# Window attention with a depthwise convolution: a second buffer for the normalised row, the kernels merged on another engine, transfers cut and queued anew

### What is the reference?

```python
def ref(x, ...):                      # x: 32 x 256 x 56 x 56, f32
    shortcut = x
    x = (x - bn_mean) * bn_gamma / sqrt(bn_var + EPS) + bn_beta
    xw = windows(x)                   # 64 interleaved windows of 7 x 7 per image
    q, k = split(einsum('oc,bchw->bohw', w_qk, xw))       # 4 heads of 64
    v = einsum('oc,bchw->bohw', w_v, xw)
    attn = softmax(q @ k.T * scale)   # 49 x 49 in each window and head
    x_spa = attn @ v
    c3, c5, c7 = (depthwise(v, w) for w in (w_conv3, w_conv5, w_conv7))
    xc = x_spa * attn_w + c3 * c3_w + c5 * c5_w + c7 * c7_w + v
    return shortcut + einsum('oc,bchw->bohw', w_proj, unwindow(xc))
```

### What does the change do?

xf gets two buffers, used in turn by row, so ScalarE waits for the split of the row before the last. The merging of the depthwise kernels moves from VectorE to POOL, between the second split and the first normalisation of probabilities. In the opening the spread of k's first row is queued ahead of the projection's weights and the rest of the first image. A store is now of half the rows of one half of the channels (two of them in the stage after the rows, one each at the start of rows 1 and 2); a load is two pieces each in rows 3 to 6, not up to three in rows 3 to 5; both are queued ahead of that row's spread of k, not behind it, the loads with a wait for the attention. The warm-up has 20 transposes, not 15.

```diff
-    WARM_UP = 15
+    WARM_UP = 20
-        xf = sb("xf", [P, KC, ROW])
+        xf = sb("xf", [P, 2, KC, ROW])
-        LOADS_BY_ROW = {3: range(0, 3), 4: range(3, 6), 5: range(6, PIECES)}
+        LOAD_ROWS = range(3, 7)
+        HALF = N1 // 2
+        STORES = 2 * KC
 # SP
-            def store(n, pieces):
-                for c in pieces:
-                    sp.dma_start(piece(out_v[n], c), piece(xb[:, n % 2], c)).then_inc(stored, 16)
+            def store(n, kc, lo, hi):
+                sp.dma_start(rows_of(out_v[n][:, kc], lo, hi), rows_of(xb[:, n % 2, kc], lo, hi)).then_inc(stored, 16)
...
-            sp.dma_start(w_in[:, NQ + NV:], w_proj_t).then_inc(wp_loaded, 16)
-            for kc in range(KC):
-                sp.dma_start(rows_of(xb[:, 0, kc], 4, N1), rows_of(x_v[0][:, kc], 4, N1)).then_inc(x_loaded, 16)
             spread_k(0, 0)
-            half = PIECES // 2
+            sp.dma_start(w_in[:, NQ + NV:], w_proj_t).then_inc(wp_loaded, 16)
+            for kc in range(KC):
+                sp.dma_start(rows_of(xb[:, 0, kc], 4, N1), rows_of(x_v[0][:, kc], 4, N1)).then_inc(x_loaded, 16)
             for i in range(B):
                 for r in range(1, N1 + 1):
+                    if r <= 2:
+                        if i:
+                            sp.wait_ge(res_done, (i + 1) * R2)
+                            store(i - 1, r - 1, HALF, N1)
+                    elif i + 1 < B and r in LOAD_ROWS:
+                        sp.wait_ge(pv_done, i * R1 + r - 1)
+                        if r == LOAD_ROWS[0]:
+                            sp.wait_ge(stored, i * STORES * 16)
+                        n = PIECES // len(LOAD_ROWS)
+                        load(i + 1, range(n * (r - LOAD_ROWS[0]), n * (r - LOAD_ROWS[0] + 1)))
                     if r < N1 or i + 1 < B:
                         spread_k(i, r)
-                    if i and r <= 2:
-                        if r == 1:
-                            sp.wait_ge(res_done, (i + 1) * R2)
-                        store(i - 1, range((r - 1) * half, r * half))
-                    if i + 1 < B and r in LOADS_BY_ROW:
-                        if r == 3:
-                            sp.wait_ge(stored, i * PIECES * 16)
-                        load(i + 1, LOADS_BY_ROW[r])
+                if i + 1 < B:
+                    sp.wait_ge(res_done, (i + 1) * R2 + 2 * HALF)
+                    for kc in range(KC):
+                        store(i, kc, 0, HALF)
 # POOL
-                whole = xf[:].rearrange("p k (j t) -> p k j t", t=T)
+                whole = xf[:, r % 2].rearrange("p k (j t) -> p k j t", t=T)
+            def merge_taps():
+                steps = [3]
+                def then(ins):
+                    steps[0] += 1
+                    ins.then_inc(pool_chain, 1)
+                    pool.wait_ge(pool_chain, steps[0])
+                def weight(w, n):
+                    flat = w.rearrange("p o a b -> p o (a b)")
+                    then(nc.gpsimd.tensor_tensor(flat, flat, cw[:, n].unsqueeze(2).broadcast_to(list(flat.shape)),
+                                                 ALU.mult))
+                weight(w7, 0)
+                for n, (w, m) in enumerate(((w5, 5), (w3, 3))):
+                    weight(w, n + 1)
+                    o = (WS - m) // 2
+                    for ob in range(KC):
+                        mid = w7[:, ob, o:o + m, o:o + m]
+                        then(nc.gpsimd.tensor_tensor(mid, mid, w[:, ob], ALU.add))
+                one = w7[:, :, WS // 2, WS // 2]
+                nc.gpsimd.tensor_tensor(one, one, ones[:].broadcast_to([P, KC]), ALU.add).then_inc(weff_ready, 1)
             split_xn(0, 1)
             split_xn(0, 2)
+            pool.wait_ge(loads, 16 * 5)
+            merge_taps()
             normalise_p(0, 0)
 # ScalarE, normalise(i, r, halves)
-                if r:
-                    act.wait_ge(xn_lo, i * R1 + r)
+                if r >= 2:
+                    act.wait_ge(xn_lo, i * R1 + r - 1)
                 for kc in halves:
                     nc.scalar.activation(
-                        xf[:, kc].rearrange("p (j a b) -> p j a b", a=WS, b=WS),
+                        xf[:, r % 2, kc].rearrange("p (j a b) -> p j a b", a=WS, b=WS),
 # VectorE
-            dve.wait_ge(loads, 16 * 5)
-            then(merge_taps(0))
             qk_low(0, 0, (2, 3))
...
                     if i == 0 and r == 1:
-                        merge_taps(1).then_inc(weff_ready, 1)
                         dve.wait_ge(shift_drawn, 1)
```

More of the change, by code:

```diff
@@ L354, in _ @@
                                  rows_of(xb[:, last % 2, kc], lo, hi)).then_inc(stored, 16)
-            sp.wait_ge(stored, (last * PIECES + KC * (len(cuts) - 1)) * 16)
+            sp.wait_ge(stored, (last * STORES + KC * (len(cuts) - 1)) * 16)
         @block.gpsimd
@@ L865, in weights_low @@
                 low(w[:, 1].rearrange(flat), w_in[:, cols], up, w[:, 0].rearrange(flat)).then_inc(weights_lo, 1)
-            whole = xf[:].rearrange("p k (j t) -> p k j t", t=T)
+            whole = xf[:, 0].rearrange("p k (j t) -> p k j t", t=T)
             high0, low0 = (xn[:, u, 0, :, :, 0:T] for u in range(2))
```

### What does the profiler show before the change?

How to read it: one execution, slowest core, us unless ns; L and a number is a source line. 1 busy time by engine, 2 the same in 40 slices (tenths; PEclk the granted TensorE clock), 3 DMA queues, 4 the chain that set the end, 5 groups by cost and what they waited for, 6 DMA issues and landing times.

```text
span 612.1 us, 24299 instructions; the slowest of 8 cores (596.9 to 612.1 us)
## 1 busy us (share of the span) xinstructions
PE 538.8 (88%) x11093; PEld 419.6 (69%) x11093; DVE 397.0 (65%) x746; ACT 322.8 (53%) x581; POOL 206.5 (34%) x206
## 2 busy tenths in 40 slices
PE   5697899989999897898998998899998899898895
PEld 3476667768875665676885776677985667768773
DVE  5685767775597554566479656666479556674496
ACT  6475767774343564556443556556342566553431
POOL 9420333333244333334143443334144433341031
PEclk9786778888888887899999999899999989998898
DMA  7410443111001443311100455311100442111006
GB/s 196 116 37 21 108 108 81 29 29 31 3 1 43 160 130 103 117 40 29 31 2 1 134 165 165 98 30 29 30 3 1 133 135 54 29 29 31 2 1 211
DMA packets 34838, 41.24 MB, mean 67 GB/s; under 512 B 4656, under 2 KB 28208, under 8 KB 34736
## 3 DMA queue, kind: packets, MB, share of 16 engines
q1 hardware_dynamic: 34736, 39.69, 23.0%
HBM read 13.99 MB, written 12.85 MB: 44 GB/s over the span
## 4 chain that ended last, share of the span: by engine, by line
PE 52%; DVE 23%; POOL 10%; issue 6%; ACT 5%; SPq 1%; DMA 1%; ACTq 0%; DVEq 0%
PE ps L476 14%; PE ps L494 9%; PE ps L577 8%; PE ps L618 6%; PE ps L551 5%; DVE xb L950 4%; PE ps L519 4%; POOL xn L399 3%; POOL Pn L404 3%; POOL xn L395 3%; DVE Pn L902 3%; PE ps L596 3%; PE ps L538 3%; DVE q L857 3%; ACT xf L705 3%
## 5 line engine op out<-in xcount | busy, mean ns | idle before, releaser
L476 PE MATMUL ps<-xn,wqk 128*128 128x392 f16 x768 | 157.1, 364 | 1.6 <-DVE wqk L857 1.1
L404 POOL TENSOR_TENSOR Pn<-Pn,rs 128x392 f32<-128x392 f32 x64 | 53.7, 859 | 267.2 <-DVE rs L911 267.1
L476 PEld LDWEIGHTS ps<-xn,wqk 128*128 128x128 f16 x768 | 76.7, 104 | 69.0 <-issue 18.7
L494 PE MATMUL ps<-wv,xn 128*64 128x128 f16 x3072 | 98.7, 227 | 2.2 <-issue 2.1
L494 PEld LDWEIGHTS ps<-wv,xn 128*64 128x64 f16 x3072 | 92.4, 115 | 7.9 <-issue 6.9
L705 ACT ACTIVATE xf<-xb,bna 128x392 f32<-128x392 f32 x64 | 70.1, 1104 | 29.6 <-POOL xn L399 28.9
L412 POOL TENSOR_TENSOR xc<-O,xc 128x392 f16<-128x392 f32 x47 | 43.3, 934 | 120.7 <-ACT xc L757 120.7
L857 DVE SCALAR_TENSOR_TENSOR q<-ps,q 128x392 f16<-128x392 f32 x64 | 34.0, 564 | 75.5 <-ACT q L716 74.9
L618 PE MATMUL ps<-xc,wp 128*128 128x392 f16 x384 | 72.3, 340 | 5.1 <-DVE xb L950 4.7
L551 PE MATMUL ps<-pt,vc 64*64 64x49 f16 x3072 | 55.3, 218 | 21.1 <-issue 19.8
L731 ACT ACTIVATE Pn<-Pn 128x392 f32<-128x392 f32 x64 | 34.5, 538 | 64.9 <-DVE Pn L902 64.9
(11 more groups left out here) (75 smaller groups left out, 691.4 us busy)
## 6 DMA issues: line engine op xcount, KB each, us to landing
kd<-k SPq DMA_DIRECT2D x64, 196.0 KB, 3.3
xb<-in_x SPq DMA_DIRECT2D x24, 392.0 KB, 5.5
out_x<-xb SPq DMA_DIRECT2D x24, 392.0 KB, 4.5
out_x<-xb SPq DMA_DIRECT2D x2, 980.0 KB, 5.7
xb<-in_x SPq DMA_DIRECT2D x2, 784.0 KB, 10.4
xb<-in_x SPq DMA_DIRECT2D x2, 588.0 KB, 8.6
out_x<-xb SPq DMA_DIRECT2D x2, 588.0 KB, 4.4
O<-in_w_qk_t SPq DMA_DIRECT2D x1, 512.0 KB, 6.3
```

The source lines that it names most:

```text
L404: nc.gpsimd.tensor_tensor(Pw[:, b], Pw[:, b], rs[:, b].unsqueeze(2).broadcast_to([P, N2, T]), ALU.mult).then_inc(p_ready, 1)
L476: m = nc.tensor.matmul(tokens(qk_parts(0, g)[1]), wqk[:, u, kc, h * P:(h + 1) * P], xn[:, v, r % 2, kc, :, 0:T], start=(n == 0 and kc == 0 ...
L494: m = nc.tensor.matmul(ps[DH * e:DH * (e + 1), bank, j % WB * CP:(j % WB + 1) * CP], xn[:, u, r % 2, kc, j], wv[:, v, kc, e], start=(n == ...
```

### How fast was the old version?

| | |
|---|---|
| time, median of 3 executions | 612.28 us (605.33 to 614.44) |
| the profiled execution: time, span of its slowest core | 613.85 us, 612.1 us |
| spans of the 8 cores | 596.9 to 612.1 us |
| busy: TensorE, VectorE, ScalarE, POOL | 88%, 65%, 53%, 34% |
| granted TensorE clock, slowest core | 0.912 of full speed |
| bytes moved by DMA | 41.24 MB, mean 67 GB/s |
| chain that ended last: TensorE, VectorE, POOL, issue, ScalarE | 52%, 23%, 10%, 6%, 5% |

### What did the forecast say?

The prediction took TensorE, busy 88%, and a loop through the other engines as the limits. Savings of 8 us (q), 10 (first image), 10 (stops) and 3 (opening) sum to 31: 612 becomes 581 us, between 562 and 601.

### What happened to the run time?

Change in run time: -6.0%.

The kernel after takes 573.02 us (median; 569.49 to 580.72), the kernel before, run beside it, 610.25 us (605.33 to 614.44). The ratio is 0.940, with a 95% interval of 0.929 to 0.950: faster by 6.0%. The profiled execution took 572.83 us; its slowest core, the one shown here, has a span of 571.0 us, against 612.1 us before.

What follows compares the result with a forecast made beforehand.

Steps and rivals of the forecast that it cites:

- The loop: Later rows: POOL's split and normalised row hold ScalarE and q, 12.47 us a row; a second buffer saves 8 us.
- The first image: First image, about five rows: the same loop, lengthened by building the taps; half of 4.2 us each, 10 us saved.
- The stops: Middle of the attention: 19.8 us in 13 stops, read as instructions late behind data; smaller pieces save half, 10 us.
- the sum: Whole kernel: the savings counted for q, the first image, the stops and the opening, 31 us, so 612 becomes 581.
- the prediction's terms for q and the stops: TensorE's wait for q ahead of the scores, 8 us saved, and its stops inside the attention, 10 us saved.
- The opening: Opening: first scores wait 5.92 us for k's spread and q; both go, but merging moves to POOL, so 3 us.
- The other side: 18 rows with transfers: k's spread lands 2 to 3 us late, giving back 45 us; 626 us, chance 0.04.

### Why was the prediction right?

The prediction was 581 us, faster, from a loop of about 12.5 us per row, stops of TensorE behind large transfers, and an earlier opening. The measured time is 573 us.

**The main cause.** A row of the kernel before, in images 2 to 4, was held by one of two things. One was a loop: POOL normalises the probabilities, splits the next row in two steps, ScalarE may only then write the normalised row, and q waits behind that; 12.47 us per row. The other was stops of TensorE inside the attention, 19.8 us in 13 stops in the whole span. The change takes the first away and halves the second, and a row then runs at TensorE's own 10.49 us. The gain needs both: with the single buffer put back into the kernel after, it took 592.5 us, a ratio of 0.980 to the kernel before and not 0.940, and TensorE waited 22.3 us for q. Each part alone is held back by the other limit: with the second buffer alone the ratio was 0.979, and the stops stayed at 16.8 us; with the new transfers alone it was 0.984, and the wait for q grew from 11.3 to 18.5 us; both together gave 0.952 (0.940 to 0.964, which still takes in the 0.963 of the two multiplied), the opening's part alone 0.988, all three 0.940.

**The loop: right, and under-sized in one term.** The prediction took 8 of the 11.3 us that TensorE waited for q, and said that TensorE's own work would be the limit next. All 11.3 us went, and in the rows of images 2 to 4 the chain of waits after consists of TensorE's jobs, but for short waits ahead of the scores.

**The first image: near in size, in part by luck.** The prediction took 10 us there, half of the 4.2 us of split and normalised row in each of about five rows. On core 1, the slowest, which the profiles show, 9.3 us came, but only 5.5 us of it in the rows; 3.8 us came in the stage after them, where the clock of this die was 0.81 in that execution of the kernel before and 1.00 after, which the change does not explain. On cores 4 to 7, the other die, without that low clock, the first image gave 4.4 to 8.6 us. And TensorE's own work did not become the limit there: a row still takes 13.56 us, through ScalarE and VectorE, which build the taps.

**The stops: right in size.** The prediction took half of the 19.8 us that TensorE stops inside the attention; 10.0 us are left. That they come from transfers is shown as far as they halved, to 9.4 us, in the kernel in which only the transfers were changed. That it is the arrival of instructions, as the prediction read it, the traces bear out in two ways. The places go by the count of instructions: they move by 19 or 20 matmuls per row, are the same in two kernels with different timing, and came five matmuls earlier with five more transposes in the warm-up. And the trace has the packets of the instruction queue, on the page of the kernel before (packets, MB, share of 16 engines):

```profile
q8 instruction: 88, 1.44, 1.0%
```

Each has 16384 bytes. In the second image of before, packets end at 202.96, 216.28, 231.88 and 247.50 us, and the four stops end 1.38 to 1.51 us later, at 204.34, 217.69, 233.39 and 248.88 us. The same holds on all cores in all eight kernels that were profiled (before, after, and six with parts of the change): each of the 592 stops of over 0.5 us in the attention that no engine explains ends 1.0 to 1.6 us after such a packet, while on the mean one packet comes in 7 us (612.1/88).

Why a packet comes late is not shown as directly: besides the halving, the four stops of that image begin 5.4 to 5.8 us after the first issue of a row's store or load, but one of 1.28 us, at 558.23 us in the last image, comes more than 60 us after the last of these.

The Trainium skill, in "Runtime: NRT & Kernel Launch", section "Instruction fetch mechanics", says that instructions are refilled in blocks of 256 and that crossing a block's boundary is mostly hidden. The trace agrees with such blocks, by the packets (88 of 256 instructions are 22528, and TensorE's matmuls and weight loads before are 22186, to which its waits come) and by the places (a row has 272 matmuls with as many weight loads, 544 instructions, 32 over two blocks, to which TensorE's waits are to be added; 19 or 20 matmuls are 38 to 40 instructions); "mostly hidden" does not hold in this case, with 19.8 us of stops.

**What the sum left out: the clock.** The prediction counted waits and gave them back at one for one. But after most of the long stops TensorE's clock is lower for a while. In the second image of before, behind the stop of 2.16 us, the chain of waits (L551 is the attention, L476 q and k) and the granted clock (third column from the end, by stretches) read:

```profile
202.19 2.16 issue
204.34 0.36 PE ps L551 x10
204.71 5.82 PE ps L476 x24
```

```profile
201.00:202.30 1.30, 1.19 (x78) 1.09 (x73) 1.26 (x4) 0.47 (x2) 0.00 (x0) 1.00 1.00 372
204.70:207.50 2.80, 2.80 (x12) 1.31 (x12) 0.57 (x1) 0.50 (x1) 2.72 (x4) 0.59 0.03 6
```

The clock is full ahead of the stop and 0.59 of full in the first half of q and k behind it, which is mostly the lower of its two levels (1.2 of 2.4 GHz); the 24 matmuls take 5.82 us where after they take 4.19 us. Not every stop does this: behind one of 2.27 us, at 484.00 us before, they took 4.19 us, and behind one of 1.28 us 5.82 us; what decides it is not shown. The Trainium skill says in "TensorE: Matmul & The Clock Gate", section "What's actually happening", that the clock is set by "how busy the PE has been recently"; the stretch agrees. In images 2 to 4 the prediction's terms for q and the stops were 18 us; 26.9 us came (15.6 + 4.8 + 6.5). On cores 4 to 7 it was 22.7 to 32.6 us. By the traces of the slowest core, the wait for q gave 11.3 us there. The stops in the attention gave 9.6 us (18.1 to 8.5), of which 4.4 us went to more waiting ahead of the scores (2.0 to 6.4). The six slow q and k before (5.58 to 6.60 us) cost 10.3 us over 4.19 us each, the one after (5.47 us) 1.3 us: 9.0 us. Together 25.5 us.

**The opening: right in kind, too small on the core shown.** The first scores waited 5.92 us before; the prediction counted 3 us of it, because the merging now stands ahead of POOL's first normalisation. It does, and TensorE waits 3.6 us there, but 4.9 us remained (0.8 to 5.9 us over the eight cores). The opening's part alone had a ratio of 0.988, with an interval of 0.980 to 0.996 that takes in 4.9 us.

**The other side.** The prediction named one way to end slower: k's spread, queued behind the new transfers, might come 2 to 3 us late in the rows that have them. It did not: the waits ahead of the scores for nothing that the profile shows are 0.8 us at most. A load that came late did cost the gain when the new transfers were queued behind k's spread: the kernel then took 604.4 us, a ratio of 0.995, and ScalarE waited 21.0 us for loads, not 4.2 us.

### What carries over to other kernels?

When two limits of nearly the same length alternate from row to row, each part that lifts one shows only a share of its worth until the other is lifted too; price them together, with the next limit (here TensorE's own 10.5 us) as the bound. A wait on TensorE costs its own length and, often, slower matmuls behind it (six times in images 2 to 4 of before, 10.3 us in all). A stop that no engine explains, always at the same count of instructions, can be a block of instructions that lands late: look for the packets of the instruction queue. And when a load is cut into pieces over more rows, look which engine first reads the last piece: here that leaves less than a row.

### What was not expected of the hardware?

The instruction queue can be read in the trace: TensorE's stops in the attention end 1.0 to 1.6 us after a packet of 16384 bytes has landed, 592 times out of 592 for stops of over 0.5 us, in the eight kernels.

In the first image of before, the cores of one die had a granted clock of 0.79 or 0.80, those of the other 0.92 to 0.95, and TensorE's busy time was 151 to 153 us and 143 to 145 us. From 143 to 180 us, in the stage after the rows, core 1 of the first die had 0.81 while TensorE was busy for all 37.00 us, core 4 of the other 1.00. In the other seven kernels' profiles every core has 1.00 in that stage. It cost some 3 to 4 us there (48.8 us on core 1, 44.6 to 45.7 us on cores 4 to 7), and yet the spans were nearly alike (medians of 603.8 and 602.8 us). So TensorE's busy time and the mean clock of one core can mislead: on core 1 the busy time fell by 25 us and the idle time by 16 us with the change, on cores 4 to 7 by 6 to 18 us and by 25 to 27 us.
